# Cross-attention and expert FFN on 8 cores: new load order, score order, fused projection bias, split of 4 experts, and idle products

### Which function is being tuned?

```python
def block(x, ctx, mask, ...):                 # x (32,56,128), ctx (32,1500,128), all f32
    h = layernorm(x)
    q, k, v = h @ Wq + bq, ctx @ Wk + bk, ctx @ Wv + bv
    s = where(mask == 0, -1e9, q @ k.T / sqrt(128))
    o = softmax(s) @ v @ Wo + bo
    x = x + layernorm(o) * g0 + beta0
    n = rmsnorm(layernorm(x)) * norm_weight
    shared = relu(n @ sw1 + sb1) @ sw2 + sb2              # 128 -> 512 -> 128
    p = sigmoid(n @ router_w.T)                           # 8 experts, top 2, weights normalized
    routed = sum over e of comb[:, e] * (relu(n @ ew1[e] + eb1[e]) @ ew2[e] + eb2[e])
    return x + shared + routed
```

### What was edited?

The load of transposed chunk (0, 0) moves to ScalarE's queue, ahead of the mask; transposed chunk (1, 0) is loaded right after pair 0's, and pair 0's natural ctx ahead of transposed chunks (1, 1) and (1, 2). The queries of both pairs are made ahead of all scores. `scores(1, 0)` moves ahead of `turn_probs(0, 0)`, and `max_of(1, 2)` and `shift(1)` ahead of `tail1(0)`. The projection's bias is accumulated in the bank of the projection (`proj_bias`) instead of added by VectorE. `turn_x(0)` moves behind `pv(1, 2)`. Six batches of 6 idle products are added. The FFN does 4 experts pair by pair instead of 5.

```diff
-SPLIT = 5
+SPLIT = 4
+BETWEEN = 6
 @block.sync
-            for c in range(SC):
-                load_ctxT(0, c)
+            load_ctxT(0, 1)
+            load_ctxT(0, 2)
+            load_ctxT(1, 0)
             sp.dma_start(mats2[:, :], mats2_d).then_inc(mats2_in, 16)
             for c in range(SC):
                 load_ctxN(0, c)
+            load_ctxT(1, 1)
+            load_ctxT(1, 2)
             for c in range(SC):
-                load_ctxT(1, c)
-            load_ctxN(1, 0)
-            load_ctxN(1, 1)
-            load_w(0)
-            load_ctxN(1, 2)
-            for e in range(1, NX):
+                load_ctxN(1, c)
+            for e in range(NX):
                 load_w(e)
 @block.tensor
+            def proj_bias(p):
+                mm(S[p][1][0:T2, 0:D], ones[:, 0:T2], row[:, 0:D], start=True, stop=False)
+                mm(S[p][1][0:T2, 0:D], bv_rep[:, 0:T2], Wo, start=False, stop=False)
             turn_x0(0)
+            turn_x0(1)
             mask_scores(0, 0)
             make_q(0)
-            turn_x0(1)
             mask_scores(0, 1)
+            make_q(1)
             mask_scores(0, 2)
             make_cq(0)
-            pe.wait_ge(q_made, 1)
+            make_cq(1).then_inc(cq_mm, 1)
+            pe.wait_ge(q_made, 2)
             scores(0, 0)
-            make_q(1)
-            make_cq(1).then_inc(cq_mm, 1)
+            warm(BETWEEN)
             scores(0, 1)
+            warm(BETWEEN)
             scores(0, 2)
-
+            pe.wait_ge(cq_made, 1)
+            mask_scores(1, 0)
+            mask_scores(1, 1)
+            mask_scores(1, 2)
+            scores(1, 0)
             mm(Wvo_bank[:, 0:D], WvT, Wo, start=True, stop=True).then_inc(Wvo_mm, 1)
-            mask_scores(1, 0)
-            mask_scores(1, 1)
-            mask_scores(1, 2)
-            mm(rows_bank[:, 0:D], bv_rep[:, :], Wo, start=True, stop=False)
-            mm(rows_bank[:, 0:D], ones[:, :], row[:, 0:D], start=False, stop=True)
-            mm(rows_bank[:, D:4 * D], ones[:, :], row[:, D:4 * D], start=True, stop=True).then_inc(rows_mm, 1)
+            warm(BETWEEN)
             turn_probs(0, 0)
+            mm(rows_bank[:, 0:3 * D], ones[:, :], row[:, D:4 * D], start=True, stop=True).then_inc(rows_mm, 1)
             turn_probs(0, 1)
             turn_probs(0, 2)
             pv(0, 0)
+            proj_bias(0)
             pv(0, 1)
             pv(0, 2)
-            scores(1, 0)
+            scores(1, 1)
             turn_o(0)
-            scores(1, 1)
+            scores(1, 2)
             proj(0)
-            scores(1, 2)
             turn_probs(1, 0)
             turn_probs(1, 1)
             pv(1, 0)
             turn_probs(1, 2)
+            warm(BETWEEN)
             pv(1, 1)
-            turn_x(0)
+            proj_bias(1)
+            warm(BETWEEN)
             pv(1, 2)
+            turn_x(0)
+            warm(BETWEEN)
 @block.scalar
+            act.dma_start(ctxT[:, 0, 0, :, :], ctxT_in[0, 0]).then_inc(ctxT_here[0][0], 16)
             act.dma_start(mi[:, :], mask.rearrange("b o k -> (b o) k")).then_inc(mask_in, 16)
 @block.vector
             def tail1(p):
-                own(V.tensor_tensor(a1[:, p, :], S[p][1][0:T2, 0:D], bvo_bc, ALU.add))
-                own(V.bn_stats(st1[:, p, :], a1[:, p, :]))
+                own(V.bn_stats(st1[:, p, :], here))
             shift(0)
+            max_of(1, 0)
             make_o1(0)
-            max_of(1, 0)
             max_of(1, 1)
-            dve.wait_ge(rows_made, 1)
-            tail1(0)
             max_of(1, 2)
             shift(1)
+            tail1(0)
+            copy_pT(1, 0)
             tail2(0)
-            copy_pT(1, 0)
             tail3(0)
```

More of the change, by code:

```diff
@@ L47 @@
 WARM = (29, 2)
+BETWEEN = 6
+LONG = 14
 SCALE = 1.0 / float(D) ** 0.5
@@ L95, in build @@
         Wvo = sb("Wvo_sb", [P, D])
-        rows = sb("rows_sb", [T2, 4 * D])
-        bvo_bc, g0_bc, beta_bc, sb2_bc = (rows[:, i * D:(i + 1) * D] for i in range(4))
+        rows = sb("rows_sb", [T2, 3 * D])
+        g0_bc, beta_bc, sb2_bc = (rows[:, i * D:(i + 1) * D] for i in range(3))
         xn0 = sb("xn0_sb", [T2, NP, D])
@@ L104, in build @@
         o1T = sb("o1T_sb", [P, T])
-        a1 = sb("a1_sb", [T2, NP, D])
         a2 = sb("a2_sb", [T2, NP, D])
@@ L140, in build @@
         OM = [ps(f"O{p}_ps") for p in range(NP)]
-        Wqk_bank, xq_bank, cq_bank = S[1][0], [OM[1], S[1][1]], S[1][0]
+        Wqk_bank, xq_bank, cq_bank = S[1][0], [OM[1], OM[0]], S[1][0]
         rows_bank, Wvo_bank = OM[1], OM[1]
@@ L147, in y_slot @@
         def y_slot(e, p):
[L149 to L152, removed]
+            return (OM[p], e) if e < SPLIT else (S[1][1 + p], e - SPLIT)
         mats1_in, mats2_in, row_in, b2_in = sem("mats1_in"), sem("mats2_in"), sem("row_in"), sem("b2_in")
@@ L250, in _, with warm @@
             mm, tr = pe.matmul, pe.transpose
-            def warm(n):
+            def warm(n, bank=OM[0]):
                 for _ in range(n):
-                    mm(OM[0][:, 0:P], idle[:, :], idle[:, :], start=True, stop=True)
+                    mm(bank[:, 0:P], idle[:, :], idle[:, :], start=True, stop=True)
             def mask_scores(p, c):
@@ L303, in turn_o @@
                 tr(S[p][0][:, 0:P], o1[:, p, :], ident[:, :]).then_inc(o1_turned, 1)
+            def proj_bias(p):
+                mm(S[p][1][0:T2, 0:D], ones[:, 0:T2], row[:, 0:D], start=True, stop=False)
+                mm(S[p][1][0:T2, 0:D], bv_rep[:, 0:T2], Wo, start=False, stop=False)
             def proj(p):
                 pe.wait_ge(o1T_made, p + 1)
-                mm(S[p][1][0:T2, 0:D], o1T[:, p * T2:(p + 1) * T2], Wvo[:, :], start=True, stop=True).then_inc(projected, 1)
+                mm(S[p][1][0:T2, 0:D], o1T[:, p * T2:(p + 1) * T2], Wvo[:, :], start=False, stop=True).then_inc(projected, 1)
             def turn_x(p):
@@ L330, in _ @@
             make_cq(0)
-            pe.wait_ge(q_made, 1)
+            make_cq(1).then_inc(cq_mm, 1)
+            pe.wait_ge(q_made, 2)
             scores(0, 0)
-            make_q(1)
-            make_cq(1).then_inc(cq_mm, 1)
+            warm(BETWEEN)
             scores(0, 1)
+            warm(BETWEEN)
             scores(0, 2)
+            pe.wait_ge(cq_made, 1)
[3 more added lines that the diff above has]
+            scores(1, 0)
             pe.wait_ge(mats2_in, 16)
             mm(Wvo_bank[:, 0:D], WvT, Wo, start=True, stop=True).then_inc(Wvo_mm, 1)
-            pe.wait_ge(cq_made, 1)
-            mask_scores(1, 0)
-            pe.wait_ge(q_made, 2)
-            mask_scores(1, 1)
-            mask_scores(1, 2)
-            pe.wait_ge(Wvo_made, 1)
-            pe.wait_ge(bv_rep_made, 1)
             pe.wait_ge(ones_set, 1)
             pe.wait_ge(row_in, 16)
-            mm(rows_bank[:, 0:D], bv_rep[:, :], Wo, start=True, stop=False)
-            mm(rows_bank[:, 0:D], ones[:, :], row[:, 0:D], start=False, stop=True)
-            mm(rows_bank[:, D:4 * D], ones[:, :], row[:, D:4 * D], start=True, stop=True).then_inc(rows_mm, 1)
+            warm(BETWEEN)
             turn_probs(0, 0)
+            pe.wait_ge(Wvo_made, 1)
+            mm(rows_bank[:, 0:3 * D], ones[:, :], row[:, D:4 * D], start=True, stop=True).then_inc(rows_mm, 1)
             turn_probs(0, 1)
@@ L357, in _ @@
             pe.wait_ge(pT_act, 1)
+            pe.wait_ge(bv_rep_made, 1)
+            proj_bias(0)
             pv(0, 1)
@@ L360, in _ @@
             pv(0, 2)
-            scores(1, 0)
+            scores(1, 1)
             turn_o(0)
-            scores(1, 1)
+            scores(1, 2)
+            pe.wait_ge(rows_made, 1)
             proj(0)
-            scores(1, 2)
             turn_probs(1, 0)
             turn_probs(1, 1)
-            pe.wait_ge(rows_made, 1)
             pe.wait_ge(pT_dve, 3)
@@ L492, in _ @@
             act.wait_ge(rows_mm, 1)
-            copy(rows[:, :], rows_bank[0:T2, :]).then_inc(rows_made, 1)
+            copy(rows[:, :], rows_bank[0:T2, 0:3 * D]).then_inc(rows_made, 1)
             take_o(0)
@@ L585, in tail1 @@
                 dve.wait_ge(projected, p + 1)
-                own(V.tensor_tensor(a1[:, p, :], S[p][1][0:T2, 0:D], bvo_bc, ALU.add))
-                own(V.bn_stats(st1[:, p, :], a1[:, p, :]))
+                here = S[p][1][0:T2, 0:D]
+                own(V.bn_stats(st1[:, p, :], here))
                 own(V.bn_aggr(mv1[:, p, :], st1[:, p, :]))
                 V.tensor_scalar(ve1[:, p:p + 1], mv1[:, p, 1:2], LN_EPS, None, ALU.add).then_inc(a_stat, 1)
-                own(V.scalar_tensor_tensor(out=a2[:, p, :], in0=a1[:, p, :], scalar=mv1[:, p, 0:1], in1=g0_bc,
+                dve.wait_ge(rows_made, 1)
+                own(V.scalar_tensor_tensor(out=a2[:, p, :], in0=here, scalar=mv1[:, p, 0:1], in1=g0_bc,
                                            op0=ALU.subtract, op1=ALU.mult))
@@ L665, in _ @@
             dve.wait_ge(comb_made, 1)
-            dve.wait_ge(downed, 4 * MC)
+            dve.wait_ge(comb_turned, 1)
```

(13 more changed lines are left out.)

### What does the profiler show before the change?

One profiled execution on the slowest core, in us unless ns is written; L12 is line 12 of the kernel. 1 busy time (PEld: TensorE's weight loads), 2 busy tenths in 40 slices (PEclk: granted clock), 3 DMA queues, 4 the chain that ended last, 5 costly groups with the idle time before them and its releaser, 6 DMA issues.

```text
span 75.8 us, 1336 instructions; the slowest of 8 cores (70.3 to 75.8 us)
## 1 busy us (share of the span) xinstructions
PE 66.6 (88%) x485; PEld 54.5 (72%) x485; DVE 26.5 (35%) x92; ACT 31.5 (42%) x85; POOL 7.7 (10%) x23
## 2 busy tenths in 40 slices
PE   4969699969999993199999999999999999999930
PEld 4955243225989530188888999999999999899920
DVE  2186030560340169841001651068707100000980
ACT  0614002046140010552315788878786656436400
POOL 6660000000040003040000340000000000000000
PEclk9999555796555999755599999999999999999999
DMA  0979999899999999999920000000000000000002
GB/s 12 180 182 293 296 345 287 271 320 342 321 333 326 354 350 350 359 335 305 335 110 13 0 0 4 0 0 0 9 0 0 0 0 0 0 9 0 0 0 61
DMA packets 3728, 11.57 MB, mean 153 GB/s; under 512 B 429, under 2 KB 1029, under 8 KB 3722
## 3 DMA queue, kind: packets, MB, share of 16 engines
q1 hardware_dynamic: 3568, 11.40, 47.5%
q10 hardware_dynamic: 154, 0.09, 0.5%
HBM read 11.37 MB, written 0.11 MB: 151 GB/s over the span
## 4 chain that ended last, share of the span: by engine, by line
PE 73%; DVE 10%; DMA 9%; issue 1%; SPq 1%; ACT 1%; DVEq 0%
PE S_ps L389 18%; PE O_ps L296 12%; PE S_ps L405 9%; PE O_ps L405 9%; PE S_ps L280 9%; DMA ctxT_sb<-in_ctxT_dram 9%; PE S_ps L288 8%; DVE acc_sb L611 4%; DVE pmax_sb L558 2%; PE O_ps L351 1%; ACT probs_sb L474 1%; PE S_ps L266 1%; PE O_ps L349 1%; PE S_ps L303 1%; DVE mc_sb L566 1%
## 5 line engine op out<-in xcount | busy, mean ns | idle before, releaser
L505 ACT ACTIVATE H_sb<-S_ps,mats_sb 128x112 f32<-128x112 f32 (+1 forms) x56 | 21.2, 380 | 10.9 <-PE S_ps L389 8.4
L389 PE MATMUL S_ps<-xT_sb,w_sb 128*128 128x112 f32 (+1 forms) x112 | 23.6, 294 | 0.0
L389 PEld LDWEIGHTS S_ps<-xT_sb,w_sb 128*128 128x128 f32 x112 | 16.9, 191 | 0.2 <-issue 0.2
L405 PE MATMUL O_ps<-w_sb,H_sb 128*112 128x128 f32 x64 | 12.4, 275 | 0.0
L405 PE MATMUL S_ps<-w_sb,H_sb 128*112 128x128 f32 x64 | 10.4, 274 | 0.0
L405 PEld LDWEIGHTS S_ps<-w_sb,H_sb 128*112 128x112 f32 x64 | 9.1, 177 | 0.3
L296 PE MATMUL O_ps<-ctxN_sb,PT_sb 125*64 125x128 f32 x96 | 9.1, 360 | 0.0
L288 PEld LDWEIGHTS S_ps<-ident_sb,probs_sb 128*125 128x125 f32 x24 | 5.3, 326 | 4.9 <-ACT probs_sb L474 4.6
L405 PEld LDWEIGHTS O_ps<-w_sb,H_sb 128*112 128x112 f32 x64 | 8.8, 178 | 0.0
L280 PE MATMUL S_ps<-ctxT_sb,qT_sb 128*56 128x500 f32 x24 | 8.2, 792 | 0.6 <-DMA ctxT_sb<-in_ctxT_dram 0.6
L288 PE MATMUL S_ps<-ident_sb,probs_sb 128*125 128x128 f32 x24 | 6.2, 439 | 2.8 <-ACT probs_sb L474 2.8
(11 more groups left out here) (114 smaller groups left out, 55.0 us busy)
## 6 DMA issues: line engine op xcount, KB each, us to landing
w_sb<-in_w_dram SPq DMA_DIRECT2D x9, 512.0 KB, 18.4
ctxN_sb<-in_ctx_dram SPq DMA_DIRECT2D x6, 512.0 KB, 14.0
ctxT_sb<-in_ctxT_dram SPq DMA_DIRECT2D x6, 500.0 KB, 10.4
mats_sb<-in_mats_dram SPq DMA_DIRECT2D x1, 151.0 KB, 7.9
mats_sb<-in_mats_dram SPq DMA_DIRECT2D x1, 129.0 KB, 2.7
X_sb<-in_x_dram SPq DMA_DIRECT2D x1, 112.0 KB, 2.7
out_dram<-fin_sb SPq DMA_DIRECT2D x1, 56.0 KB, 1.6
out_dram<-fin_sb ACTq DMA_DIRECT2D x1, 56.0 KB, 1.7
```

Of the source, the lines that this page charges most:

```text
L389: mm(UB[n % UR][:, 0:(p1 - p0) * T2], w[:, e, m * P:(m + 1) * P], xT[:, p0 * T2:p1 * T2], start=True, stop=True)\
L405: last = mm(bank[0:T2, i * D:(i + 1) * D], h, w2, start=(m == 0), stop=(m == MC - 1))
L505: A(H[:, n % HR, 0:(p1 - p0) * T2], UB[n % UR][:, 0:(p1 - p0) * T2], ACT.Relu, bias=b1[:, b:b + 1]).then_inc(relued, 1)
```

### How long did it take before?

| what | value |
|---|---|
| time, median of 3 runs | 77.6 us (77.28 to 78.55) |
| profiled execution | 77.56 us, span of its slowest core 75.8 us |
| spans of the 8 cores | 75.8, 75.7, 74.8, 73.1, 72.5, 74.3, 70.3, 75.5 us |
| mean granted TensorE clock of the 8 cores | 0.864, 0.864, 0.953, 0.904, 0.971, 0.883, 0.948, 0.976 |
| busy, core 0 | PE 66.6, PEld 54.5, DVE 26.5, ACT 31.5, POOL 7.7 us |
| loads | 11.57 MB, DMA engines busy until about 41 us |

### What was expected?

TensorE was taken to bound the stretch, much of it at low clock. 77.6 - 1 - 1.5 - 1.5 - 0.2 + 1.8 + 1 + 0.5 = 76.7, taken as 76.4 us for the slowest core's clock; range 74.0 to 78.5.

### What happened to the run time?

The edit cost 2.6% of the run time.

| kernel | time, median (range) | ratio to the kernel before, 95% interval |
|---|---|---|
| before | 77.6 us | 1 |
| changed | 79.71 us (78.84 to 80.02, 5 runs) | 1.026 (1.018 to 1.034) |

What follows compares the result with a forecast made beforehand.

Steps and rivals of the forecast that it cites:

- the term for the start: Before the first score: mask behind 500 KB and both queries ahead, about 1 us later, partly hidden, so 0.5 us lost.
- The cushion: At the start: TensorE waits up to 8.4 us for the first transposed chunk, so delay there is partly hidden.
- Both queries first: Before the first score: both pairs' queries, with the queued mask, start it about 1 us later, counted as 0.5 us.
- Filling the first wait and holding the clock: Attention's middle: gains of about 1 us (first exponential wait), 1.5 us (clock), some 1.5 us (pair 1's last maximum).
- The idle products: Batches of 0.7 us between pair 0's scores and pair 1's value products: 2.8 us minus about 1 us hidden.
- The end of attention: In front of the FFN: pair 1's bias products and the turn of x0 with its copy cost 0.5 us each.
- The FFN itself: Behind 40 us: TensorE at full clock, hardly changes; four experts pair by pair instead of five may save 0.2 us.
- The strongest way to the slower side: Clock stays low, idle products only lengthen busy stretches, start slips 1.5 us: about 79.3 us; chance of slower 0.23.
- my clock term: From 15 to 26 us at clock 0.69: filling the first wait wins 1.5 of roughly 3 us lost.

### Why was the prediction wrong?

**The outcome.** I forecast 76.4 us, 1.2 us less than before, and the kernel took 79.7 us, 2.1 us more. The main cause is the first transposed chunk's load, 500 KB, that was moved to ScalarE's queue: it shares the DMA engines with the small loads that everything begins with. On core 0 the 129 KB of matrices for the first product landed 6.4 us after their issue instead of 2.7, and TensorE stood 3.4 us. With that load alone put back the kernel took 76.9 us, 2.8 us less; with that load alone moved in the old kernel four runs took 78.9 to 81.2 us, 1.4 to 3.7 us more than its 77.5. The second cost is the six batches of idle products: without them it took 78.1 us, 1.6 us less. Without both it took 75.3 us: what else is in the change is a gain of about 2 us, 2.5%.

**The step that failed.** It is the term for the start. I wrote that the mask queues behind 500 KB on ScalarE's queue and that both queries come ahead of the first score, "about 1 us later, at a start that waited for its chunk anyway, so 0.5 us". The first score came 4.4 us later on the average of the cores (8.7 to 13.1) and the first exponential 4.3 us. Without idle products the first exponential still came 3.3 us later (16.2 to 19.5), so that is what stands against my 0.5. Of it 2.0 us is the load (17.5 with the load put back too); of the 1.3 us that stay, the order of the queries accounts for some 0.8, and the rest is open. The slowest core pays more than this average, as it is one of those where the matrices came last (4.8 to 6.9 us to land over the eight cores, 2.6 to 4.0 before).

I looked for the harm on ScalarE's own queue (the mask) and took SyncE's as untouched. VectorE's work on the mask did start about 1 us later (5.3 to 6.5 us on the average), but it follows X's first statistics by 1.7 us in both kernels, and it was under way before the set-up product, which started at 7.1 us: the matrices held TensorE up, not the mask. The load named in the chain before, the first chunk's, 6.75 us behind an issue at 1.69, and the DMA row of the profile, at nine, seven, nine and nine tenths from 1.9 us on, say that the engines were full almost from the start: a transfer that goes ahead does so at the cost of the others in flight. The Trainium skill has it on the page "DMA: Bandwidth & Descriptors", section "Issuing engines are not separate DMA queues": loads started from different engines run on the same 16 DMA engines and interleave, and what is saved is the time to initiate them. The traces agree, with X at 4.3 us instead of 2.7 and the matrices at 6.4 instead of 2.7. The chunk itself did land 1.5 us earlier (0.82 + 6.1 = 6.9 us against 8.4), which nobody waited for.

The cushion was misread too. I wrote that TensorE waits for its first chunk up to 8.4 us; its wait for that chunk was 0.6 us, as the line of the score products in the profile before says, and from 4.1 us on the time before it went mostly to the set-up and query products. Of a delay of 3.4 us it could hide no more than that.

**Both queries first.** That is half of the first score's delay (10.9 us with the load back, 8.7 with the queries also put back), but the same products then stand behind the first scores, and the exponentials moved by only 0.8 us. A product that every path to the maxima must pass costs here about the same in front as behind.

**Filling the first wait and holding the clock.** I counted 1 us for pair 1's first scores in the wait for pair 0's exponentials, 1.5 us for the clock from 15 to 26 us, and 1.5 us for pair 1's last maximum ahead of pair 0's normalization: 4.0 together. From the first exponential to the last, the changed kernel is 3.2 us shorter (15.2 to 12.0 on the average). Pair 0's bias products, 0.8 us on core 0 (26.28 to 27.08), lie in this stretch, and I had put them at nothing; with them the gain itself has about the size that I gave it, and what was wrong is the term left out. The clock gain is in it: a turn product took 337 ns on average instead of 439, a value product 298 instead of 360 (slowest core of either profile). It doesn't come from the idle products, since both halves are as short without any (3.5 and 8.6 us, against 3.4 and 8.6), nor from the load or the order of the queries, which leave them within 0.1 us of that when put back. That it comes from the real products in the wait is the likeliest reading, but no run took those out alone, and the wait that they filled was small: in the kernel before, TensorE was busy for 4.29 of the 5.00 us from 14 to 19 us on core 0, so 0.7 us was there to fill where I counted 1.

**The idle products.** I had 2.8 us minus 1 that is hidden, 1.8 us. Measured are 1.6 to 1.9 us (1.7 with the load back), so this term had the right size, in part by luck: I had four batches of 0.7 us and left two out, while on core 0 the two between pair 0's scores took 0.75 us each, three more 0.34 each, and the last lay in a wait: 2.5 us on the path. They gave next to nothing for it: between pair 0's scores 1.5 us of idle products made the twelve score products at most 0.3 us shorter, and nothing behind them.

**The end of attention.** For pair 1's bias products and the turn of pair 0's normalized x in front of the FFN I had 0.5 us each. The stretch from the last exponential to the FFN grew by 1.1 us, of which 0.4 us is idle products, so 0.7 was measured for 1.0 foreseen. The FFN itself moved by 0.1 us for 0.2 foreseen.

**The strongest way to the slower side** that I named was a clock that stays low, with idle products that only lengthen and a start slip of 1.5 us: 79.3 us. The time was close, but it was reached in another way: the slip was nearly three times as large, and the products behind it ran faster than before, not as slowly.

**The range.** I put 78.5 at its upper end. With the 3.3 us measured for the start instead of 0.5, my own sum of 76.7 would have been 79.5, and the measured time is 79.7. That it comes so close is partly luck, as smaller errors offset each other: 0.8 us too much gain in the middle (the bias products left out), 0.3 us too much loss at the end.

### What carries over to other kernels?

Before a large load is moved ahead on another queue, look at how busy the DMA engines are in that stretch and which small loads head the chain: here the small ones paid, though they were on another queue than the large one. When a wait is to be filled, fill it with real work from further down the list; idle products in a stretch where the engine doesn't wait cost most of their length (1.0 us for the 1.5 us between pair 0's scores), and an experiment without them is one constant. A milestone that moves (the first score) is only worth what the next common one (the first exponential) moves with it.

### What did the runs show of the hardware?

The profile's granted clock and the products' own lengths don't always agree. In the changed kernel core 0 shows a clock of 1.00 from 14 to 19 us (and from 7.7 to 14 us as well):

```profile
14.00:19.00 5.00, 5.00 (x24) 1.60 (x22) 1.15 (x2) 0.17 (x1) 0.00 (x0) 1.00 1.02 332
```

but its first two chunks' score products there take (ns, shortest, median, longest):

```profile
L277 PE MATMUL S_ps<-ctxT_sb,qT_sb x8: 1041/1051/1082, 14.0 to 17.4; 128*56 128x500 f32 x8
```

which is as long as in the kernel before at a granted clock of 0.56 (8.5 to 15 us):

```profile
L280 PE MATMUL S_ps<-ctxT_sb,qT_sb x4: 1041/1047/1080, 8.6 to 9.5; 128*56 128x500 f32 x4
```

and nearly twice the 580 ns of the shortest ones. So a mean clock of 0.978 beside 0.864 did not mean that these products ran faster; the lengths of like products are the safer reading, and I had taken my clock term from the former.

The second thing is how long TensorE stays slow in this phase although it is nearly always occupied. In the kernel with neither the moved load nor idle products the set-up products of core 0 started at 4.9 us, TensorE was busy for 11.46 of the 11.60 us from there to 16.5, and its twelve score products, from 11.56 to 16.54, took 1041 ns at the median; with idle batches between them (the load back) the second group still took 1.85 us. What brings the clock back, these runs do not say. The idle products between the groups did not do it reliably: the twelve products took 4.75 us with them and 5.09, 4.98 and 4.45 us in three executions without.
